# Three buffers for the projected block, stores two slots behind their sums, earlier keys, five feed-forward input buffers

### Which function is being tuned?

```python
def attn(x, Wq, bq, Wdown, bdown, Wup, bup, Wout, bout):   # D=1024, H=16, latent 256
    q = x @ Wq + bq
    kv = (x @ Wdown + bdown) @ Wup + bup
    q = q.reshape(B, T, 16, 64)
    k, v = jnp.split(kv.reshape(B, T, 16, 128), 2, axis=-1)
    q, k = apply_rope(q), apply_rope(k)        # same token on both sides
    att = softmax(jnp.einsum('bthd,btgd->bthg', q, k) / sqrt(64.))
    return jnp.einsum('bthg,btgd->bthd', att, v).reshape(B, T, D) @ Wout + bout
def ffn(x, w_gate, w_up, w_down):              # hidden 3072, int32 weights times 1/127
    h = silu(x @ wg.T) * (x @ wu.T)
    return h @ wd.T
x = x + layernorm(attn(layernorm(x), ...))
x = x + layernorm(ffn(layernorm(x), ...))
```

### What does the change do?

`ob` and the weight sums' output `pout` get three buffers for two. A W block's store is issued at slot 18 of its block's count and no more at 17, the residual's load at 10 and no more at 9, and the weight sums' stores two slots after their sums instead of one. POOL loads integer weights two steps ahead instead of three. The K projections of a tile end in slot 10 (before: 12) and its last V pair moves to slot 11; the moves of keys and the key mask are issued one to two slots earlier, V's stores and loads at other slots. The first 8 blocks of the feed-forward have five input buffers in place of two; these lie over the later ring buffers, so ring pieces 2 to 4 are loaded at slot 132. The F jobs begin two slots later, and there is one more slot.

```diff
-        9: ["V6", "V7", "Q7"], 10: ["K2", "K3", "K4", "K5"], 11: ["K6"], 12: ["K7"]}
+        9: ["K2", "K3", "Q7"], 10: ["K4", "K5", "K6", "K7"], 11: ["V6", "V7"]}
-MOVE = {"K0": (5, 11), "K1": (8, 13), "mK": (9, 14), "Q": (13, 10), "mQ": (14, 11)}
+MOVE = {"K0": (5, 10), "K1": (8, 11), "mK": (9, 12), "Q": (13, 10), "mQ": (14, 11)}
+VSTORE = ({3: 0, 5: 1, 7: 2, 9: 3}, {3: 0, 6: 1, 7: 2, 12: 3})
+VLOAD = ({5: 0, 7: 1, 9: 2, 11: 3}, {5: 0, 8: 1, 10: 2, 15: 3})
-    if n >= F_AT + 4 and (n - F_AT) % 2 == 0 and (n - F_AT - 4) // 2 < 8:
+    if n >= F_AT + 6 and (n - F_AT) % 2 == 0 and (n - F_AT - 6) // 2 < 8:
-LAST = NSLOT + 18
+LAST = NSLOT + 19
...
-        ob = sbuf(sta, "ob", [128, 2, D], F32)
+        ob = sbuf(sta, "ob", [128, 3, D], F32)
-        pout = sbuf(sta, "pout", [128, 2, 5, 256], BF16)
+        pout = sbuf(sta, "pout", [128, 3, 5, 256], BF16)
+        pieces2 = sbuf(yp_st, "pieces2", [128, 2, PW], BF16)
+        yldp = sbuf(yp_st, "yldp", [128, 5, D], F32)
-            PREP_STORE.setdefault(at + 1, []).append(i)
+            PREP_STORE.setdefault(at + 2, []).append(i)
...
-                if (n - 9) % 4 == 0 and 0 <= (n - 9) // 4 < NBLK:
+                if (n - 10) % 4 == 0 and 0 <= (n - 10) // 4 < NBLK:
-                if (n - 17) % 4 == 0 and 0 <= (n - 17) // 4 < NBLK:
-                    B = (n - 17) // 4
+                if (n - 18) % 4 == 0 and 0 <= (n - 18) // 4 < NBLK:
+                    B = (n - 18) // 4
                     sp.wait_ge(S["g_add"], B + 1)
-                    sp.dma_start(y1_s[B], ob[:, B % 2, :]
-                                 ).then_inc(S["y1s%d" % (B % 2)], 16)
+                    sp.dma_start(y1_s[B], ob[:, B % 3, :]
+                                 ).then_inc(S["y1s%d" % (B % 3)], 16)
-                if n >= F_AT and (n - F_AT) % 2 == 0 and (n - F_AT) // 2 < 8:
-                    f_load((n - F_AT) // 2)
+                for F in {F_AT: (0, 1), F_AT + 1: (2,), F_AT + 2: (3,), F_AT + 3: (4,),
+                          F_AT + 6: (5,), F_AT + 8: (6,), F_AT + 10: (7,)}.get(n, ()):
+                    f_load(F)
+                if n == F_AT + 20:
+                    sp.wait_ge(S["f_ln"], 8)
+                for g in {F_AT + 4: (0,), F_AT + 9: (1,), F_AT + 20: (2, 3, 4)}.get(n, ()):
+                    wait_stored(sp, 2 * g)
+                    wait_stored(sp, 2 * g + 1)
                     piece(g)
...
-                    if i + 3 < NPREP_A:
-                        if i >= 1:
-                            gp.wait_ge(S["pout%d" % ((i - 1) % 2)], prep_stored(i - 1))
-                        gp.dma_start(pin[:, (i + 3) % 4, :, :], ffw_r[i + 3]
+                    if i + 2 < NPREP_A:
+                        if i >= 2:
+                            wait_stored(gp, i - 2)
+                        gp.dma_start(pin[:, (i + 2) % 4, :, :], ffw_r[i + 2]
...
-                    if b == 0 and a >= 2:
-                        dve.wait_ge(S["y1s%d" % (a % 2)], 16 * (a // 2))
+                    if b == 0 and a >= 3:
+                        dve.wait_ge(S["y1s%d" % (a % 3)], 16 * (a // 3))
```

More of the change, by code:

```diff
@@ L78, in slot_jobs @@
         out += [("X", t + 2, b) for b in range(4) if XT_SLOT[b] == s]
-    if n >= F_AT + 4 and (n - F_AT) % 2 == 0 and (n - F_AT - 4) // 2 < 8:
-        out.append(("F", 0, (n - F_AT - 4) // 2))
+    if n >= F_AT + 6 and (n - F_AT) % 2 == 0 and (n - F_AT - 6) // 2 < 8:
+        out.append(("F", 0, (n - F_AT - 6) // 2))
     return out
 FIRST = -2 * SLOTS
-LAST = NSLOT + 18
+LAST = NSLOT + 19
 JOBS = []
@@ L104 @@
     ["csa", "cst", "cbv", "cbo", "ones", "wl_d", "wl_k", "wl_v", "wl_q0", "wl_q1", "wl_o",
-     "xin0", "xin1", "xin2", "xr0", "xr1", "y1s0", "y1s1",
+     "xin0", "xin1", "xin2", "xr0", "xr1", "y1s0", "y1s1", "y1s2",
      "shK0", "shK1", "shQ0", "shQ1", "shQ2", "shQ3", "mkK",
@@ L108 @@
      "vst0", "vst1"] + ["vld%d" % i for i in range(NV)]
-    + ["pin0", "pin1", "pin2", "pin3", "pout0", "pout1", "g_prep", "g_ve", "g_pow", "g_rs1", "g_rsa", "g_add",
+    + ["pin0", "pin1", "pin2", "pin3", "pout0", "pout1", "pout2", "dout0", "dout1", "g_prep", "g_ve", "g_pow", "g_rs1", "g_rsa", "g_add",
        "g_bq8",
@@ L115 @@
     + ["r%d" % i for i in range(NRING)]
-    + ["yl0", "yl1", "yr0", "yr1", "yo0", "yo1",
+    + ["yp%d" % i for i in range(5)] + ["yl0", "yl1", "yr0", "yr1", "yo0", "yo1",
        "u_m", "u_a", "u_d", "u_silu", "u_h", "u_hl", "d_m", "d_a", "d_d", "d_hs",
@@ L198, in build_program, with yl, yl_wait @@
         pin = sbuf(sta, "pin", [128, 4, 4, 256], BF16)
-        pout = sbuf(sta, "pout", [128, 2, 5, 256], BF16)
+        pout = sbuf(sta, "pout", [128, 3, 5, 256], BF16)
         sta.close()
         qab, kab = (qab0, qab1), (kab0, kab1)
+        def yl(F):
+            return yldp[:, F % 5, :] if F < 8 else yld[:, F % 2, :]
+        def yl_wait(e, F):
+            if F < 8:
+                e.wait_ge(S["yp%d" % (F % 5)], 16 * (F // 5 + 1))
+            else:
+                e.wait_ge(S["yl%d" % (F % 2)], 16 * ((F - 8) // 2 + 1))
         stb = ExitStack()
@@ L211, in build_program @@
         mvF = sbuf(stb, "mvF", [128, 8, 4], F32)
+        yp_st = ExitStack()
+        pieces2 = sbuf(yp_st, "pieces2", [128, 2, PW], BF16)
+        yldp = sbuf(yp_st, "yldp", [128, 5, D], F32)
+        yp_st.close()
         ring = sbuf(stb, "ring", [128, NRING, PW], BF16)
@@ L241, in build_program, with wait_stored, wait_down_stored @@
             PREP_STEP.setdefault(at, []).append(i)
-            PREP_STORE.setdefault(at + 1, []).append(i)
-        def prep_stored(i):
-            return 32 * (i // 2 + 1) + 16 * max(0, (i - 48) // 2 + 1)
+            PREP_STORE.setdefault(at + 2, []).append(i)
+        def wait_stored(e, i):
+            e.wait_ge(S["pout%d" % (i % 3)], 32 * (i // 3 + 1))
+        def wait_down_stored(e, i):
+            e.wait_ge(S["dout%d" % (i % 2)], 48 * (i // 2 + 1))
         LN1_AT = {}
@@ L266, in f_load @@
                 b = 8 * t + FBLOCK[i]
-                if F >= 2:
+                if F >= 10:
                     sp.wait_ge(S["f_ln"], F - 1)
-                sp.wait_ge(S["y1s%d" % (b % 2)], 16 * (b // 2 + 1))
-                sp.dma_start(yld[:, F % 2, :], y1_s[8 * t + FBLOCK[i]]
-                             ).then_inc(S["yl%d" % (F % 2)], 16)
+                elif 5 <= F < 8:
+                    sp.wait_ge(S["f_ln"], F - 4)
+                sp.wait_ge(S["y1s%d" % (b % 3)], 16 * (b // 3 + 1))
+                sem = S["yp%d" % (F % 5)] if F < 8 else S["yl%d" % (F % 2)]
+                sp.dma_start(yl(F), y1_s[b]).then_inc(sem, 16)
             def z_load(Z):
@@ L305, in down_store @@
                 q, o = pinb[:, i % 4, 0:4:3, :], poutb[:, i % 2, :, :]
-                sem = S["pout%d" % (i % 2)]
+                sem = S["dout%d" % (i % 2)]
                 c, hf = divmod(i - 48, 2)
@@ L339, in _ @@
                     par = T % 2
-                    vb = {3: 0, 6: 1, 7: 2, 10: 3}.get(s)
+                    vb = VSTORE[T > 0].get(s)
                     if vb is not None:
@@ L349, in _ @@
                                 ).then_inc(S["vst%d" % (B % 2)], 16)
-                    vb = {5: 0, 8: 1, 11: 2, 14: 3}.get(s)
+                    vb = VLOAD[T > 0].get(s)
                     if vb is not None:
@@ L390, in _ @@
                                 ).then_inc(S["mkQ%d" % w], 16)
-                if (n - 9) % 4 == 0 and 0 <= (n - 9) // 4 < NBLK:
-                    B = (n - 9) // 4
+                if (n - 10) % 4 == 0 and 0 <= (n - 10) // 4 < NBLK:
+                    B = (n - 10) // 4
                     if B >= 2:
@@ L406, in _ @@
                     sp.wait_ge(S["p_s"], F_AT // 2)
-                if n >= F_AT and (n - F_AT) % 2 == 0 and (n - F_AT) // 2 < 8:
-                    f_load((n - F_AT) // 2)
[L409 to L412, removed]
+                for F in {F_AT: (0, 1), F_AT + 1: (2,), F_AT + 2: (3,), F_AT + 3: (4,),
[6 more added lines that the diff above has]
+                    wait_stored(sp, 2 * g + 1)
                     piece(g)
                 for i in PREP_STORE.get(n, []):
-                    q, o = pin[:, i % 4, 0:4:3, :], pout[:, i % 2, :, :]
+                    q, o = pin[:, i % 4, 0:4:3, :], pout[:, i % 3, :, :]
                     sp.wait_ge(S["g_prep"], i + 1)
                     dst = gu_s[i // 2][:, i % 2, :].rearrange("p (m x) -> p m x", m=7)
[L418 to L424, removed]
+                    sp.dma_start(dst[:, 0:2, :], q).then_inc(S["pout%d" % (i % 3)], 16)
+                    sp.dma_start(dst[:, 2:7, :], o).then_inc(S["pout%d" % (i % 3)], 16)
+            for k in range(3):
+                sp.wait_ge(S["y1s%d" % k], 16 * ((NBLK - 1 - k) // 3 + 1))
+            for i in range(NPREP_A - 3, NPREP_A):
+                wait_stored(sp, i)
             sp.wait_ge(S["p_job"], NJOB)
@@ L429, in _ @@
                     if t == 0 and k == 24:
-                        sp.wait_ge(S["pout0"], prep_stored(NPREP - 2))
```

(78 more changed lines are left out.)

### Where does the old version spend its time?

The page is one execution under the profiler, slowest core; times in us unless marked ns, Lnnn a source line. Parts: engine busy times, 40 slices in busy tenths (PEclk is TensorE's granted clock), DMA queues, the critical chain, the costliest instruction groups (busy, mean ns, idle before and its releaser), DMA issues.

```text
span 1746.9 us, 29488 instructions; the slowest of 8 cores (1725.3 to 1746.9 us)
## 1 busy us (share of the span) xinstructions
PE 1386.2 (79%) x9128; PEld 630.1 (36%) x9280; DVE 1120.0 (64%) x1728; ACT 668.7 (38%) x1234; POOL 575.6 (33%) x750
## 2 busy tenths in 40 slices
PE   3566758676676945698788899989899979899993
PEld 1233333333333423343333344434344334344441
DVE  2245546565555658586676777866787777787843
ACT  2234535353544633343331254422344322444312
POOL 2233545555446554366601420002500013400006
PEclk9777979788887966899999999999999999999997
DMA  8986768686867776398964774435764545754445
GB/s 141 172 171 140 175 161 202 169 198 163 204 166 190 154 200 239 105 227 215 258 221 158 254 231 148 148 133 191 267 205 148 177 143 170 265 190 150 146 151 169
DMA packets 215665, 319.33 MB, mean 183 GB/s; under 512 B 114992, under 2 KB 150832, under 8 KB 215472
## 3 DMA queue, kind: packets, MB, share of 16 engines
q1 hardware_dynamic: 202056, 292.78, 55.9%
q0 software_dynamic: 13456, 24.65, 9.4%
HBM read 258.65 MB, written 74.97 MB: 191 GB/s over the span
## 4 chain that ended last, share of the span: by engine, by line
PE 45%; DMA 19%; SPq 11%; DVE 10%; POOL 7%; issue 7%; ACT 1%; POOLq 0%; DVEq 0%; ACTq 0%
PE ps L740 26%; PE ps L800 12%; DMA dn_s<-poutb 3%; DMA y_s<-ob 3%; SPq L377 3%; PE ps L623 3%; DMA vt_s<-v_tm 2%; DMA kab<-kab 2%; DMA kab<-cb_mask 2%; POOL ob L511 2%; DVE ob L1009 1%; SPq L345 1%; DMA yld<-y_s 1%; DVE hs L1108 1%; SPq L356 1%
## 5 line engine op out<-in xcount | busy, mean ns | idle before, releaser
L740 PE MATMUL ps<-xS,ring 128*128 128x512 bf16 x1881 | 459.3, 382 | 40.0 <-DVE cd L1224 18.4
L740 PEld LDWEIGHTS ps<-xS,ring 128*128 128x128 bf16 x1920 | 174.8, 98 | 296.0 <-issue 119.9
L800 PE MATMUL ps<-ring,hs 128*128 128x512 bf16 x939 | 219.7, 391 | 13.3 <-DVE hs L1108 12.1
L740 PE MATMUL ps<-xB,ring 128*128 128x512 bf16 x752 | 199.1, 385 | 0.8
L623 PE MATMUL ps<-w_o,aoT 128*128 128x512 bf16 x475 | 150.3, 471 | 38.8 <-ACT aoT L842 11.0
L466 POOL TENSOR_SCALAR mvF<-mvF 128x1 f32<-128x1 f32 x32 | 21.9, 685 | 467.2 <-DVE mvF L984 466.2
L1009 DVE TENSOR_TENSOR ob<-ps,bout 128x512 f32<-128x512 f32 x64 | 44.1, 689 | 169.8 <-DMA y_s<-ob 119.5
L923 ACT COPY gpost<-ps 128x512 f32<-128x512 f32 x96 | 56.2, 586 | 236.2 <-PE ps L740 235.5
L800 PEld LDWEIGHTS ps<-ring,hs 128*128 128x128 bf16 x960 | 95.2, 100 | 129.1 <-issue 26.4
L616 PE MATMUL ps<-xlnT,w_q 128*128 128x512 bf16 x496 | 124.5, 398 | 8.8 <-DVE ob L1009 5.8
L854 ACT ACTIVATE pex<-ps,nmx 128x64 bf16<-128x64 f32 x512 | 118.5, 333 | 14.3 <-DVE nmx L1050 14.3
(11 more groups left out here) (98 smaller groups left out, 2168.1 us busy)
## 6 DMA issues: line engine op xcount, KB each, us to landing
ring<-gu_s SPq DMA_DIRECT2D x96, 896.0 KB, 6.4
ring<-dn_s SPq DMA_DIRECT2D x48, 896.0 KB, 5.0
xin<-x SPq DMA_DIRECT2D x64, 256.0 KB, 6.2
xres<-x SPq DMA_DIRECT2D x64, 256.0 KB, 6.1
y_s<-ob SPq DMA_DIRECT2D x32, 512.0 KB, 6.4
yld<-y_s SPq DMA_DIRECT2D x32, 512.0 KB, 6.2
yres<-y_s SPq DMA_DIRECT2D x32, 512.0 KB, 6.5
y<-cd SPq DMA_DIRECT2D x64, 256.0 KB, 4.9
```

Of the source, the lines that this page charges most:

```text
L740: mm = pe.matmul(psap[:, bank, :], ring[:, g % NRING, w0:w0 + 128], rhs, start=(k == 0 and M not in ("M7", "M6")), stop=(k == 3), skip_gro ...
L800: mm = pe.matmul(psap[:, bank, :], lhsT, ring[:, g % NRING, r * 512:(r + 1) * 512], start=(c == 0 and M not in ("M7", "M6")), stop=(c == 1 ...
```

### How long did it take before?

| | |
|---|---|
| time, median of 3 | 1751.37 us (1750.63 to 1755.27) |
| time of the profiled execution | 1748.43 us |
| its span (slowest core, core 2) | 1746.9 us |
| spans of the 8 cores | 1725.3 to 1746.9 us |
| PE busy | 1386.2 us (79%) |
| DVE, ACT, POOL busy | 1120.0, 668.7, 575.6 us |
| PE busy from 249.54 to 326.27 us, one attention tile | 55.90 of 76.73 us |
| PE busy from 850 to 1300 us, feed-forward | 410.85 of 450 us |

### What did the forecast say?

Attention tiles were taken as bound by waits between engines working in a fixed order, no engine being full. Gains of 9 to 10 us in each of seven tiles, 65 us in all, gave 1686 us, range 1645 to 1729.

### Faster or slower?

Run time went down by 5.8%.

| | before | after |
|---|---|---|
| time, median of 4 | 1751.0 us (1747.56 to 1755.27) | 1650.87 us (1645.59 to 1651.99) |
| ratio, 95% interval | | 0.9421 (0.9392 to 0.945) |
| spans of the 8 cores | 1725.3 to 1746.9 us | 1621.7 to 1648.6 us |
| PE busy, share of the span | 1386.2 us, 79% | 1373.2 us, 83% |

The change takes 100 us, 5.8%, where 65 us were forecast. The profiles are of the slowest core each: core 2 before, core 6 after.

A forecast was written before the change was run, and what follows sets the result against it.

The forecast's parts named there:

- A third buffer takes the 119.5 us, earlier keys most of the 62.6: Attention tiles: a third buffer should end DVE's 119.5 us store waits; earlier keys, most of PE's 62.6 us mask waits.
- With the store's wait go SyncE's stand before the store and the late issue of the key moves: Attention part: once the 119.5 us store wait goes, SyncE's stand and the late key moves should go with it.
- "They can't all go", 9 to 10 us for a full tile: Attention tiles: of some 26 us of waits per tile, 9 to 10 go, as PE's 55.90 and transfers' 58 us remain.
- The fear that they stretch as they crowd together: Attention transfers, at 0.76, stretch and the key mask still comes last: 1757 us; slower was given 0.06.
- Seven tiles: Attention part: the gain of 9 to 10 us comes in each of seven tiles, 65 us in all.
- Little of POOL's 91.9 us, its wait for the weight sums' stores, is on the chain: Attention part: POOL's 91.9 us before its weight sums shrink, but little of that is on the chain of waits.
- Three late ring loads and one more slot cost a few microseconds: Added work: one slot and three ring loads made late cost a few microseconds at most.

### Why the direction was right and the size too small

The kernel took 1650.87 us for 1751.0. The forecast was 1686 us, a gain of 65, and the time lies near the lower end of the stated range.

**The main cause.** In each tile of attention two waits for transfers stood on the chain: DVE's for the store of the projected block two earlier (119.5 us in all before), and PE's at the tile's start for the mask behind the moved keys (62.6 us). Each hid part of what the other's removal gives. With the third buffer alone the kernel gained 1.2% (21 us), with the new order of keys and values alone 1.6% (27 us), with both 3.9% (69 us). In tiles 1 to 6 they took off 14.1, 16.3 and 56.5 us. So there the buffer was worth 40.2 us with the new keys in place, and the new keys 42.4 us with the buffer in place. With the buffer alone each full tile gained 5.9 us up to its last scores and lost about 3 of them before the next tile's first, where PE stood for the mask, 76.9 us in all. With the new keys alone DVE stood 120.7 us for the stores. And all of the change but the buffer and the store's later slot gave 1.1%. The two parts together are the cause of about 70 of the 100 us, and neither can be called the cause by itself. The change without the keys alone was not run.

**A third buffer takes the 119.5 us, earlier keys most of the 62.6.** Right: no row is left of the first, 13.0 us of the second. The Trainium skill, in "DMA: Bandwidth & Descriptors", section "Anatomy of one DMA — SWDGE (gpsimd) path", tells of transfers issued by GpSimd that the semaphore's update can't fire until the last byte is confirmed landed. It also says that DMA engines do not wait on semaphores, the issuing sequencer does. The store here is issued by SyncE, so for the first the trace has only this: in the tile from 326 to 403 us before, the store's 5.85 us end at 346.05 us and DVE resumes 0.1 us later; how much of them lies behind the last byte the row doesn't show. With the second the trace agrees: it was SyncE's sequencer that stood, 160.0 us in all, for the sums of projected blocks, at the residual's load right ahead of the store, with the key moves behind it.

**With the store's wait go SyncE's stand before the store and the late issue of the key moves.** This step failed. With the third buffer alone SyncE stood 136.5 us of the 160.0, and PE's wait for the mask grew. With the new keys alone the mask's wait fell to 5.4 us while SyncE stood 135.2 us.

**"They can't all go", 9 to 10 us for a full tile.** This is the term that was mis-sized: the five full tiles 1 to 5 gained 14.0 us each, as means of 8 cores from 79.1 to 65.1. As the state before I took one tile, 76.73 us, and on its core it was among the shortest of the five, which took 76.5 to 86.2 us. As the state after I took the 66.84 us of the tile with less work. That came near the 65.1 us measured, but by luck: the lighter tile had a wait of 10.82 us for a store in it, and the mask's transfer at its end, and after the change it takes 57.90 us. DVE's row in it, in the kernel before:

```profile
628.44 0.69 DVE L1009 TENSOR_TENSOR ob<-ps,bout 128x512 f32<-128x512 f32 x1 [10.82 <-DMA y_s<-ob]
```

What bounds a full tile now may be the transfers, which no run tried: they fill 0.88 to 0.95 of four full tiles of the changed kernel's slowest core. The fear that they stretch as they crowd together didn't come true in their sum (350 us over tiles 1 to 6 before, 354 after).

**Seven tiles.** From the first scores of tile 0 to those of tile 7 lie seven tiles, and they gave 81.9 us: 70.2 by the five full ones, 6.4 by tile 6 and 5.3 by tile 0. What lies outside them stood at nothing in the forecast and gave 17.6 us: 4.9 before the first scores, 4.9 in tile 7 and 7.8 behind it. Together that is 99.5 us against 65 of forecast, and about half of the miss is in the tiles and half outside them.

**Little of POOL's 91.9 us, its wait for the weight sums' stores, is on the chain.** This was not tried while the two waits stood; once they were gone it was wrong. Put on top of buffer, keys and store slot, the weight sums' third buffer and later store brought tiles 1 to 6 from 401.1 to 385.6 us, and the start of the feed-forward part from 646.4 to 630.3. In the measured time it is ratio 0.9593 to 0.9541 with intervals that overlap, so some 9 us that the time doesn't settle and the traces support.

**Three late ring loads and one more slot cost a few microseconds.** The part of the change that holds them gained. PE waited 0.6 us in all for ring loads in the changed kernel up to 700 us. The first feed-forward blocks are now transposed two slots after their normalization instead of one. The kernel that lacked only this part held PE 25.8 us before those transposes; the changed one 0.4. Its last tile fell from 58.4 to 53.4 us and the stretch up to the feed-forward part from 34.2 to 29.3, some 10 us; by the ratios, 0.9541 and 0.9421, it is 21 us, with intervals of 9 us and 5 us on either side. What of it is due to five buffers and what to the later slots was not tried.

**The later slot for the store.** With buffer and keys in place it gave nothing that can be measured: 0.9605 and 0.9593. SyncE stood 65.8 us for the sum in place of 102.1, and the time didn't follow.

### What carries over to other kernels?

Where two waits stand in every round of a loop, the gain of removing one says little of the gain of removing both (here 21 and 27 us alone, 69 together): price them as a pair, and test them as a pair before dropping either. The Trainium skill, in "Trainium Kernel Development and Optimization", Best Practices, advises double buffering to overlap transfers with work. Here two buffers left DVE standing 119.5 us, since a block's sum, its store of some 6 us and the issue queue ahead of it outlasted the time until the buffer's next use. A third one ended that wait, though alone it gave only 21 us of time. A floor for a round should be made of busy times and transfers, not of a shorter round's length, unless that round is known to be free of the waits in question. And the state before should be the mean of all full rounds on all cores, not one round: 79.1 us here, where the one that was read had 76.73.

### What did the runs show of the hardware?

Single issue instructions of SyncE can take several us. The residual's load, on the slowest core of four kernels: before; buffer and keys with the load at slot 9; the same with it at slot 10; and after. Shortest, median and longest in ns:

```profile
L396 SPq DMA_DIRECT2D xres<-x x64: 465/586/1563, 131.8 to 714.4; - x64
```

```profile
L399 SPq DMA_DIRECT2D xres<-x x64: 465/573/1786, 128.1 to 641.2; - x64
```

```profile
L399 SPq DMA_DIRECT2D xres<-x x64: 466/597/4255, 139.5 to 642.2; - x64
```

```profile
L420 SPq DMA_DIRECT2D xres<-x x64: 466/598/4689, 137.2 to 617.0; - x64
```

The median stays near 0.6 us. The longest grew with the load's move from slot 9 to slot 10 and not with the shorter tiles: the second and the third kernel differ only in the slots of this load and of the store, and their tiles 1 to 6 take 404.3 and 401.1 us. Over all kernels run and all 8 cores of each, the longest issue of this load was 0.7 to 2.4 us with slot 9, and 3.2 to 5.1 us with slot 10. Other issues were long before too: a query move took up to 6.31 us before and 6.77 after. One issue of the residual's load, 4.63 us, is on the chain of the changed kernel's tile shown above. Why it is long no run shows.

The granted clock of the tensor engine rose from 0.83 to 0.91 of 2.4 GHz over tiles 1 to 6, that is, less of the time at the lower of its two levels, with less idle time between its pieces. PE's busy time there fell from 333.17 to 315.18 us for the same matmuls. No term of the forecast held this, and how much of it shortened the tiles no run shows.
